# Routing before preparation, x requested around the slot fill, Newton scalars for both norms, eight successive tokens per partition

## What was changed

Several things change in the feed-forward parts. Eight successive tokens stand in one partition instead of tokens 128 apart, so that loads of x, r and the expert rows and the stores move 4096 contiguous bytes per partition instead of 512; the places in the experts' lists are summed accordingly (prefix within the partition, plus lower partitions, plus earlier chunks). VectorE's step routes chunk c first and prepares the next chunks after that. Both norms' scalars come from VectorE's Newton steps, for f = 1 those of r and x in one chain of 13 instructions; GpSimd has none. For f = 0 three chunks of x are requested before the first fill, the other five behind it, and the rest of the fills behind these; there is no limit any more on how many x loads are under way. The memory set to zero for the fill is divided between VectorE and GpSimd. ScalarE normalises r of chunk c + 2 within step c, before it waits for the routing, instead of r of chunk c + 3 at its end.

```diff
...
-    x_v = x_src.rearrange("(c t p) d -> c p t d", p=P, t=CT)
+    x_v = x_src.rearrange("(c p t) d -> c p t d", p=P, t=CT)
...
-                fills = ([(xe_fill[0], z, empty, xe_filled[0]) for z in range(5)]
-                         + [(y_fill, z, zeros, y_filled) for z in range(8)]
-                         + [(xe_fill[1], z, empty, xe_filled[1]) for z in range(5)])
-                per = -(-(len(fills) - 5) // (NCH - 3))
-                fill_with = {c: fills[5 + (c - 3) * per:5 + (c - 2) * per] for c in range(3, NCH)}
-                fill_with[2] = fills[:5]
+                first_fill = [(xe_fill[0], z, empty, xe_filled[0]) for z in range(5)]
+                later_fill = ([(y_fill, z, zeros, y_filled) for z in range(8)]
+                              + [(xe_fill[1], z, empty, xe_filled[1]) for z in range(5)])
...
                     def load_x(c):
-                        if c >= XA:
-                            own_wait(sp, spare_s, x_seen, c - XA + 1)
-                        sp.dma_start(X[:, c * CT:(c + 1) * CT, :], x_v[c]).then_inc(x_loaded[c % XA], 16)
+                        sp.dma_start(X[:, c * CT:(c + 1) * CT, :], x_v[c]).then_inc(x_loaded[c], 16)
...
-                    for c in range(1, XA):
+                    load_x(1)
+                    load_x(2)
+                    if f == 0:
+                        sp.wait_ge(empty_ready, 3)
+                        for dst, z, src, filled in first_fill:
+                            sp.dma_start(dst[z], src[:]).then_inc(filled, 16)
+                    if mix is not None:
+                        load_r(2)
+                    for c in range(3, NCH):
                         load_x(c)
-                    if f == 0:
-                        sp.wait_ge(zeros_ready, 3)
-                    for c in range(2, NCH):
-                        if f == 0:
-                            for dst, z, src, filled in fill_with[c]:
-                                sp.dma_start(dst[z], src[:]).then_inc(filled, 16)
                         if mix is not None:
                             load_r(c)
-                        if c + 2 >= XA and c + 2 < NCH:
-                            load_x(c + 2)
+                    if f == 0:
+                        sp.wait_ge(zeros_ready, 1)
+                        for dst, z, src, filled in later_fill:
+                            sp.dma_start(dst[z], src[:]).then_inc(filled, 16)
...
+                        if mix is not None and within(c, 2):
+                            residual_norm(c + 2, par)
                         act.wait_ge(gap_ready, c + 1)
                         nc.scalar.activation(egap[:], gap[:], ACT.Exp).then_inc(e_ready, 1)
                         fill_rows(c, j, par)
...
-                        if mix is not None and within(c, 3):
-                            residual_norm(c + 3, 1 - par)
...
                         act.sem_inc(rn_free, 2)
                         residual_norm(0, 0)
                         residual_norm(1, 1)
-                        residual_norm(2, 0)
                     normalise(0, 0)
                     steps(step)
...
                             flat = "p e t -> p (e t)"
-                            nc.tensor.matmul(POS[:].rearrange(flat), ones_b[:], counts[:].rearrange(flat),
+                            nc.tensor.matmul(POS[:].rearrange(flat), ident_b[:], counts[:].rearrange(flat),
                                              start=True, stop=False)
                             nc.tensor.matmul(POS[:], ones_b[:],
                                              carry[:].unsqueeze(2).to_broadcast([P, E, CT]),
                                              start=False, stop=False)
-                            nc.tensor.matmul(POS[:].rearrange(flat), neg_tri[:], chosen[:].rearrange(flat),
+                            nc.tensor.matmul(POS[:], before_b[:],
+                                             counts[:, :, CT - 1:CT].to_broadcast([P, E, CT]),
                                              start=False, stop=True).then_inc(pos_ready, 1)
 
...
+                    chains = itertools.count()
+                    def scalars(q, x_chunk=None, r_chunk=None):
+                        if x_chunk is not None:
+                            own_wait(dve, spare_d, mv_done, x_chunk + 1)
+                            if x_chunk >= 2:
+                                own_wait(dve, spare_d, xn_ready, x_chunk - 1)
+                        if r_chunk is not None:
+                            own_wait(dve, spare_d, rmv_done, r_chunk + 1)
+                            if r_chunk >= 2:
+                                own_wait(dve, spare_d, rn_ready, r_chunk - 1)
+                        k = slice(0 if x_chunk is not None else 1, 1 if r_chunk is None else 2)
+                        ch = Chain(dve, newton, NEWTON_STEPS * next(chains))
+                        m, ve, hb, gs, qq = mv[:, q, k], var_eps[:, k], half_bits[:, k], guess[:, k], ysq[:, k]
+                        y, n = rstd[:, q, k], nmr[:, q, k]
+                        ch.step(v.tensor_scalar(ve, m[:, :, :, 1], EPS, None, ALU.add))
...
+                        ch.step(v.scalar_tensor_tensor(n, m[:, :, :, 0], -1.0, y, ALU.mult, ALU.mult))
                         assert ch.n == NEWTON_STEPS
                         ch.wait()
-                        dve.sem_inc(pool_ln, 4)
+                        if r_chunk is not None:
+                            dve.sem_inc(r_scalars, 1)
+                        if x_chunk is not None:
+                            dve.sem_inc(x_scalars, 1)
...
                     def residual_part(c, j, par):
                         own_wait(dve, spare_d, r_loaded[par], 16 * j + 16)
-                        statistics(R, r_stat, r_mv, r_stats, rmv_done, pool_rln, c, j, par)
+                        statistics(R, c, 1 - par, 1, r_stats, rmv_done)
                         dve.sem_inc(r_seen, 1)
...
                     def mix_and_statistics(c, j, par):
-                        own_wait(dve, spare_d, x_loaded[c % XA], 16 * (c // XA) + 16)
+                        own_wait(dve, spare_d, x_loaded[c], 16)
...
-                        statistics(X, stats, mv, x_stats, mv_done, None if mix is None else pool_ln, c, j, par)
-                        dve.sem_inc(x_seen, 1)
-                        if mix is None:
-                            token_scalars(c, j, par)
+                        statistics(X, c, par, 0, x_stats, mv_done)
                     def step(c, j, par):
-                        if mix is not None and within(c, 3):
-                            residual_part(c + 3, j + 1 + par, 1 - par)
-                        if within(c, 2):
-                            mix_and_statistics(c + 2, j + 1, par)
                         ch = Chain(dve, route, ROUTE_STEPS * c)
                         dve.wait_ge(lg_ready, c + 2)
                         ch.step(v.tensor_tensor(L[:], LG[:], gate_b[:].unsqueeze(1).to_broadcast(bce), ALU.add))
...
                                                 share[:], keep[:], ALU.mult))
                         assert ch.n == ROUTE_STEPS, ch.n
                         ch.wait()
+                        if mix is not None and within(c, 3):
+                            residual_part(c + 3, j + 1 + par, 1 - par)
+                        if within(c, 2):
+                            mix_and_statistics(c + 2, j + 1, par)
+                            scalars(par, c + 2, c + 3 if mix is not None and within(c, 3) else None)
+                    if f == 0:
+                        v.memset(empty[:, :, 0:D // 2], 0.0).then_inc(empty_ready, 1)
                     if mix is not None:
-                        dve.wait_ge(nwb_loaded, 32)
                         residual_part(0, 0, 0)
+                        scalars(1, None, 0)
                         residual_part(1, 0, 1)
+                        scalars(0, None, 1)
                     mix_and_statistics(0, 0, 0)
+                    scalars(0, 0)
+                    mix_and_statistics(1, 0, 1)
                     if mix is not None:
                         residual_part(2, 1, 0)
-                    mix_and_statistics(1, 0, 1)
+                        scalars(1, 1, 2)
+                    else:
+                        scalars(1, 1)
                     steps(step)
...
                 @block.gpsimd
                 def _(pool):
-                    def norm_scalars(stat, rs, nr, done, used, made, c, j, par):
-                        own_wait(pool, spare_p, done, c + 1)
-                        if not (isinstance(j, int) and j == 0):
-                            own_wait(pool, spare_p, used, c - 1)
-                        ve, nm = var_eps[:, par], neg_mean[:, par]
-                        ch = Chain(pool, made, 4 * c)
-                        ch.step(nc.gpsimd.tensor_scalar(ve, stat[:, par, :, 1], EPS, None, ALU.add))
-                        ch.step(nc.gpsimd.tensor_scalar(nm, stat[:, par, :, 0], -1.0, None, ALU.mult))
-                        ch.wait()
```

(65 more changed lines are left out.)

58 lines of the change are left out of this document (25 added, 33 removed).

## The program it belongs to

```python
xt = x.reshape(-1, D)                        # layernorm(x), T x 128
probs = softmax(xt @ gate_w + gate_b)        # 32 experts
top_w, top_i = top_k(probs, 2); w = top_w / sum(top_w)
pos = cumsum(one_hot(top_i.reshape(-1))) - 1 # place of a token in its expert's list
valid = pos < C                              # C = 615 slots per expert
xe = zeros(E, C, D).at[expert, pos].add(xt)  # slots
ye = gelu(xe @ w1 + b1) @ w2 + b2            # 128 -> 512 -> 128, per expert
y = sum over both choices of w * ye[expert, pos] * valid
# x1 = x + 0.5*ffn(layernorm(x)); x2 = x1 + layernorm(mamba2(layernorm(x1))); out = x2 + 0.5*ffn(layernorm(x2))
```

## The kernel as it stood

| | before |
|---|---|
| median of 3 runs | 3038.5 us (3032.71 to 3040.0) |
| the profiled execution | 3037.42 us, span 3035.7 us |
| first routing: first and last indirect write start | 52.02 us, 226.56 us |
| second routing: first and last indirect write start | 2449.75 us, 2647.96 us |
| last combine: first sum starts, last begins | 2984.14 us, 3029.78 us |
| VectorE in 2450 to 2585 us | 86.17 us busy |
| GpSimd in 2450 to 2585 us | 103.48 us busy |
| DMA in 0 to 40, 40 to 80, 80 to 120 us | 0.89, 0.96, 0.99 busy; 284, 334, 294 GB/s |
| DMA in 2980 to 3035 us | 0.83 busy; 226 GB/s |

### Profiler output for the unedited kernel

The page is one execution under the profiler, slowest core; times in us unless marked ns, Lnnn a source line. Parts: engine busy times, 40 slices in busy tenths (PEclk is TensorE's granted clock), DMA queues, the critical chain, the costliest instruction groups (busy, mean ns, idle before and its releaser), DMA issues. The chain is left out here.

```text
span 3035.7 us, 42390 instructions
## 1 busy us (share of the span) xinstructions
PE 2136.3 (70%) x11440; PEld 1516.9 (50%) x11440; DVE 2141.9 (71%) x3755; ACT 1581.4 (52%) x2423; POOL 2338.3 (77%) x1493
## 2 busy tenths in 40 slices
PE   2217999237888888888888878888887322199990
PEld 2215777114555555555555555555555222177770
DVE  6431222439999999999999999999999676212214
ACT  2212333237677776767677776777766243133330
POOL 3673666419999999999999999999999467646661
PEclk9999999668999999999999999999998655599995
DMA  9704444545655665655656665565556431034436
GB/s 309 222 28 110 114 109 109 146 125 163 180 175 171 182 170 180 177 178 175 180 172 176 173 171 177 169 180 169 165 178 174 110 112 32 25 99 109 110 94 170
DMA packets 402323, 452.89 MB, mean 149 GB/s; under 512 B 47588, under 2 KB 253088, under 8 KB 399968
## 3 DMA queue, kind: packets, MB, share of 16 engines
q1 hardware_dynamic: 361632, 420.75, 48.8%
q0 software_dynamic: 30720, 24.63, 3.0%
q10 hardware_dynamic: 9856, 6.29, 0.7%
HBM read 375.18 MB, written 88.83 MB: 153 GB/s over the span
## 5 line engine op out<-in xcount | busy, mean ns | idle before, releaser
L1511 POOL TENSOR_TENSOR Hst<-Hst,Cb 128x1024 f32<-128x1024 f32 x512 | 1197.3, 2363 | 29.6 <-DVE Hst L1440 24.1
L1440 DVE TENSOR_TENSOR_SCAN Hst<-dA,DBX 128x512 f32<-128x512 f32 x768 | 890.7, 1200 | 8.6 <-ACT dA L1371 8.6
L1643 PE MATMUL Y_a<-ident,Hst 128*128 128x128 f32 x4096 | 545.0, 288 | 95.7 <-POOL Hst L1511 95.6
L790 POOL DMA_INDIRECT y_rows<-ye,rows_out x320 | 392.7, 1227 | 261.5 <-DVE ye L764 181.3
L1643 PEld LDWEIGHTS Y_a<-ident,Hst 128*128 128x128 f32 x4096 | 487.7, 148 | 195.4 <-POOL Hst L1511 115.9
L1434 DVE TENSOR_TENSOR DBX<-DTX,Bb 128x512 f32<-128x512 f32 x768 | 487.8, 680 | 45.6 <-ACT DTX L1320 32.7
L1371 ACT ACTIVATE dA<-dt,lt 128x511 f32<-128x511 f32 x768 | 488.9, 710 | 12.0 <-ACT dblT L1285 10.8
L735 ACT ACTIVATE hT<-H,b 128x615 f32<-128x615 f32 x256 | 197.9, 773 | 386.9 <-PE H L715 382.4
L572 POOL DMA_INDIRECT xe_slots<-xn,sidx x256 | 258.5, 1010 | 145.4 <-issue 124.6
L1327 ACT ACTIVATE DBX<-dt,lt 128x512 f32<-128x512 f32 x256 | 177.1, 692 | 298.1 <-DVE Hst L1440 298.1
L700 PE MATMUL Y<-w,hT 128*128 128x128 f32 (+1 forms) x2560 | 318.0, 276 | 2.1 <-DVE ye L764 2.1
(11 more groups left out here) (156 smaller groups left out, 2785.9 us busy)
## 6 DMA issues: line engine op xcount, KB each, us to landing
Cb<-bc_rows SPq DMA_DIRECT2D x512, 256.0 KB, 3.8
Bb<-bc_rows SPq DMA_DIRECT2D x384, 256.0 KB, 3.7
w<-in_w SPq DMA_DIRECT2D x128, 256.0 KB, 4.0
Bs<-bc_rows SPq DMA_DIRECT2D x128, 256.0 KB, 5.4
xe_slots<-empty SPq DMA_DIRECT2D x10, 1983.4 KB, 23.8
xe<-xe_slots SPq DMA_DIRECT2D x64, 258.0 KB
yk<-y_rows SPq DMA_DIRECT2D x32, 512.0 KB, 6.5
y_rows<-zeros SPq DMA_DIRECT2D x8, 1024.0 KB, 12.5
```

The lines of the kernel that those rows point to most:

```text
L790: nc.gpsimd.indirect_dma_start(out=y_rows, in_=ye[0:n, q, s, :], in_offset=None, out_offset=bass.IndirectOffsetOnAxis(ap=rows_out[0:n, q, ...
L1440: v_.tensor_tensor_scan(H[:, n % RH, h, :], dA[:, m % RA, h, :], DBX[:, h, :], 0.0, ALU.mult, ALU.add).then_inc(scanned, 1)
L1511: g_.tensor_tensor(H[:, n % RH], H[:, n % RH], Cb[:, s, :].unsqueeze(1).to_broadcast([P, EH, L]), ALU.mult).then_inc(h_times_c, 1)
L1643: ins = mm(Y[:, t, h * P:(h + 1) * P], H[:, n % RH, h, t * P:(t + 1) * P], ident[:], is_transpose=True, start=False, stop=(n == NST - 1 an ...
```

## Measured

New time over old: 0.9926, so faster.

The changed kernel took 3013.62 us (median of 5 runs, 3008.0 to 3019.85) against 3037.88 us for the kernel before: a ratio of 0.9926, interval 0.9911 to 0.9941, some 24 us less where 52 were forecast. The profiled executions have spans of 3011.8 and 3035.7 us.

| stage (us) | before | after | difference | forecast |
|---|---|---|---|---|
| first routing, to the experts' first transposition | 236.22 | 249.60 | +13.4 | -12 |
| first experts, to the first sum | 335.66 | 331.42 | -4.2 | -3, with the combine |
| first combine | 69.96 | 69.17 | -0.8 | |
| attention | 1751.60 | 1749.44 | -2.2 | 0 |
| second routing | 264.20 | 239.93 | -24.3 | -26 |

A forecast was written before the change was run, and what follows sets the result against it. Both routing parts were taken to end with GpSimd's 128 indirect writes, the combine with its last sum. Gains of 12 (first routing), 26 (second routing), 11 and 3 (combines) sum to 52 us: 2986 us, between 2971 and 3003.

The forecast's parts named there:

- The forecast of 26 us for this stage: Second routing: about 19 of GpSimd's 30 us of scalars remain as gain, first write 7 us earlier; together 26 us.
- VectorE would pace the chunks at about 23 us: Second routing: VectorE's new step of some 23 us, above the writes' 20.5, paces five chunks; about 19 of 30 us remain.
- the hole in the first routing: First routing: the 7.6 us hole before chunk 3's writes waits for a chunk prepared ahead of routing, and goes.
- the start of the fill: First routing: the fill is issued about 3 us earlier, behind half a megabyte less of x; 4 us won.
- the sum: Whole kernel: gains of 12 (first routing), 26 (second routing), 11 and 3 (combines) make 52 us: 2986 us.
- The first routing was to give 12 us: First routing: earlier fill, 4 us, and the later hole of 7.6 us going; together 12 us.
- 11 were forecast: Last combine: 4 KB pieces issue and land faster, so waits of up to 3.1 us per group shrink; 11 us.
- the 3 forecast: First combine: VectorE already paces, so the larger pieces give only 3 us.
- The rival forecast: VectorE's step of about 36 us over five chunks holds back logits, ScalarE and TensorE; 3055 us; chance of slower 0.02.

## Afterwards

### Why the prediction was wrong, and where it held

**What the time came from.** The whole became some 24 us faster because the second routing became 24.3 us shorter (264.20 to 239.93 us); the first routing's loss of 13.4 us is about what the other stages gained together, 12.9. In the second routing GpSimd's indirect writes had stood still for 6.5 us between chunks while it computed the norms' scalars; now VectorE computes them, and a chunk takes 23.4 us in place of 27.6. In all nine traces with the scalars on VectorE the stage took 239.5 to 241.3 us. With these scalars alone put back on GpSimd it took 276.66 us and the kernel 3049.74 us, slower than the kernel before; part of that is ScalarE's late exponential, which follows from the same move, so that the 36.7 us between the two are not the price of the scalars in the old order. The forecast of 26 us for this stage was 19 in the chunks (its own figures, a step of 22.9 us over five chunks, give 18) and 7 ahead of the first write; 18.3 and 5.8 were measured. That VectorE would pace the chunks at about 23 us, and so keep part of the gain, held. The 5.8 us ahead of the first write do not come from the scalars: with these back on GpSimd the first write came even 2.5 us sooner.

**The step that failed: the hole in the first routing.** The prediction read the hole of 7.6 us ahead of the indirect writes of chunk 3 in the kernel before as a wait for a chunk prepared ahead of routing, and let it go: "waits for a chunk prepared ahead of routing, and goes". In the trace of before VectorE's index table of chunk 3 waits 13.90 us for the indirect writes of chunk 1 to land, and ScalarE's rows wait 17.30 us for the same: two tables take turns, and one may be rewritten only when the writes that read it have landed. That wait does not depend on the order of VectorE's step. It grew: to holes of 2.83 and 15.65 us in the changed kernel's profile, and of 1.85 and 10.57 us in a second execution. With the later fills (the result rows and the slots of the second routing) held back until chunk 5's writes had landed, both holes were gone although order and preparation were as changed, and a write landed in 2.3 us in the median in 76 to 97 us where it had taken 16.3. So the holes are the late landing of the writes beside the fills. The Trainium skill, "DMA: Bandwidth & Descriptors", section "Queues, rings and completion order", says that a DMA engine takes turns between its queues, packet by packet. The trace agrees in so far as GpSimd's queue went on moving data beside the fills, but less (0.76 MB in 21 us) than was issued (1.06 MB in 20.5 us); how an engine takes turns no run here shows.

**The second step that failed: the start of the fill.** The prediction had the fill issued 3 us earlier, and 4 us won. It was issued 2.9 us later, at 12.50 us, because VectorE's half of the memory set stands behind its wait for the gate's bias, which ended at 10.22 us; the prediction gave that wait no time. The first write came 3.5 us later. With the memory set ahead of that wait the fill was requested at 6.53 us and the first write came at 48.23 us, 3.8 us earlier than in the kernel before, as forecast. The hole before chunk 3 stayed (17.64 us), and the kernel's ratio to the kernel before was 0.9916 against 0.9926 as changed, 3 us less, with intervals that overlap.

**What that makes of the sum.** The first routing was to give 12 us and cost 13.4 in the profile, 25 of the 28 us that the sum misses: 18.5 by the holes (7.6 were to go, 10.9 came) and 7.5 by the first write (4 were to go, 3.5 came), less 1 in the writes. In a second execution of the changed kernel it cost 7.4 us (end at 243.66 us). Put back together, the old order of the requests (x of chunks 3 to 7 ahead of and between the fills), the old pieces of 512 bytes and an early memory set made the kernel some 8 us faster side by side (3004.15 against 3012.38 us), though the intervals overlap. Alone, order did nothing that the time shows (3015.10 us: shorter holes, a later first write), small pieces neither (3011.64 us). The landings say more than the times. The writes of chunk 1 landed in 16.0 to 17.8 us in the median with the requests as changed, in 15.8 with the old order alone and 14.1 with the small pieces alone, but in 8.0 to 8.8 us with both, and in 9.6 in the kernel before. So the writes land later where only large pieces lie beside them, without the 512-byte pieces of x that had lain between the fills; why that is so no run shows. The slowest write of the chunk, which sets the hole, was already faster with order alone (21.2 us against 27.9 to 36.7). How many microseconds of the whole each is worth stays open, as these differences are no larger than those between executions of the same code.

**The combines.** Loads in pieces of 4096 bytes land in 5.0 us where they took 6.7, and the last combine took 4.4 us less from its first sum, with 1.4 us less of waiting ahead of it; 11 were forecast. The mechanism held and the size was off: 11 is nearly the whole of the waits behind the first sum, 11.3 us in the kernel before, and 7.2 us of them remain, up to 1.93 us between two groups. In the first combine, where VectorE paces, the sums gave 0.8 us and the wait ahead of them 1.6, near the 3 forecast.

**The other side.** The rival forecast, that VectorE's longer step would hold back the logits and take about 36 us, did not come: from the end of a Newton chain to the next routing instruction there are 0.24 us, and the step took 23.35 us.

### What to carry to other kernels

A wait is often named after the last in a chain of waits: ask what that one had waited for, before a change is credited with the wait's end. Buffers that take turns come free when the transfer that reads them has landed, not when it is issued, and beside a bulk fill small indirect writes can land late (here 16.3 us after their issue in the median, 2.3 without the fill), so that two buffers no longer cover the landing. To hold the fill back took the holes away here but cost more at the end of the stage (267.59 us in place of 249.60); more buffers were not tried. And work that is moved off the pacing engine pays until the engine that takes it paces: sum up that engine's step first, as was done here for the second routing.

### What the runs showed of the hardware

- The landing of an indirect write of 128 rows of 516 bytes ranged from 2.2 to 36.7 us in the first routing of the changed kernel, with a median of 2.4 us; the long ones lie beside the fills. With the fills held back the writes of chunk 1 landed in 2.3 us in the median and 2.6 at most.
- Beside the fills, the writes of chunk 1 landed in 14.1 to 17.8 us in the median in six traces without 512-byte pieces of x in the queue beside them, and in 8.0 to 9.6 us in four traces with such pieces there.
- In one trace each: with x of chunks 3 to 7 between the fills and ahead of them, in pieces of 4096 bytes, the first write came 10.4 us later than in the changed kernel (65.97 us), though the fill was requested only 0.5 us later; with 512-byte pieces in the same places it came at 59.66 us.
- The same first routing ended up to 6 us apart in different executions (249.60, 243.66 and 243.98 us), with holes of 18.48, 12.42 and 9.65 us and a first write at 55.56, 55.49 and 58.73 us.
